# A selective-scan kernel: each broadcast load of a quad of channels cut into four loads that take every fourth partition

### Which function is being tuned?

```python
# x: (4, 512, 256); a selective scan (16 states per channel), a layernorm, a top-2-of-8 MoE with a shared expert, a layernorm
xp = einsum('bld,pd->blp', x, W_x)                       # delta_p (64), B (16), C (16)
delta = softplus(einsum('blr,dr->bld', delta_p, W_dt) + b_dt)
A_bar = exp(einsum('bld,dn->bldn', delta, -exp(A_log)))
Bx = einsum('bld,bln->bldn', delta, B_proj) * x[..., None]
# over the 512 steps l, for each of 256 channels d and 16 states n:
h = A_bar[l] * h + Bx[l];  y[l] = einsum('bdn,bn->bd', h, C[l])
x = layernorm(x + y + x * D)
# router, top 2 of 8 experts; sorted tokens through silu(x@w1a)*(x@w1b) @ w2, plus a shared expert; layernorm
```

### What does the change do?

One load of `[16 states, 8 channels, 4 x 512]` becomes four loads. Load j (0 to 3) takes channels j and j + 4 of all 16 states, and so every fourth partition from j on: 32 partitions of 8 KB, 256 KB. All four add to the same semaphore, and the engine that uses the tile waits for 64 instead of 16 counts. Bytes, rows of 8 KB, tiles and the conditions for issuing are the same.

```diff
         def wide_is_in(eng, what, k):
 
-            eng.wait_ge(wide_in[what][k % RING], 16 * ((k - (NQ, 1)[what]) // RING + 1))
+            eng.wait_ge(wide_in[what][k % RING], 64 * ((k - (NQ, 1)[what]) // RING + 1))
...
-                sp.dma_start(wide[what][k % RING][:, :, :].rearrange("p q l -> p (q l)"),
-                             dd_d[b, what, c // 4, c % 4].rearrange("c q l -> c (q l)").unsqueeze(0)
-                             .to_broadcast([NS, GC, 4 * L])).then_inc(wide_in[what][k % RING], 16)
+
+                rows = dd_d[b, what, c // 4, c % 4].rearrange("c q l -> c (q l)")
+                for j in range(4):
+                    sp.dma_start(wide[what][k % RING][j::4, :, :].rearrange("p q l -> p (q l)"),
+                                 rows[j::4, :].unsqueeze(0).to_broadcast([NS, 2, 4 * L])
+                                 ).then_inc(wide_in[what][k % RING], 16)
```

### Where does the old version spend its time?

How to read it: one execution, slowest core, us unless ns; L and a number is a source line. 1 busy time by engine, 2 the same in 40 slices (tenths; PEclk the granted TensorE clock), 3 DMA queues, 4 the chain that set the end, 5 groups by cost and what they waited for, 6 DMA issues and landing times.

```text
span 641.3 us, 8118 instructions
## 1 busy us (share of the span) xinstructions
PE 505.5 (79%) x2150; PEld 339.8 (53%) x2150; DVE 406.6 (63%) x567; ACT 240.8 (38%) x405; POOL 295.7 (46%) x260
## 2 busy tenths in 40 slices
PE   5787671574987938779577999899999999999910
PEld 1322120132534625456344778788888888888710
DVE  0677774899899898997989678823333333333204
ACT  3624642571346713344333343422232222322203
POOL 0463792964697555974449232013333222223324
PEclk9555556678899977978879999999999999999965
DMA  2597459999999998999963854623333333332245
GB/s 84 132 277 239 98 146 238 238 239 258 267 265 235 232 263 200 258 242 226 295 141 116 336 206 120 193 34 54 55 50 51 53 57 51 51 51 42 25 90 197
DMA packets 39915, 102.63 MB, mean 160 GB/s; under 512 B 10033, under 2 KB 26417, under 8 KB 31537
## 3 DMA queue, kind: packets, MB, share of 16 engines
q1 hardware_dynamic: 32720, 92.77, 55.2%
q0 software_dynamic: 7152, 9.34, 9.2%
HBM read 84.89 MB, written 18.52 MB: 161 GB/s over the span
## 4 chain that ended last, share of the span: by engine, by line
PE 37%; POOL 4%; DMA 3%; issue 3%; DVE 2%; ACT 1%; POOLq 0%; DVEq 0%; ACTq 0%
PE bank L623 16%; PE bank L643 10%; PE bank L536 4%; PE bank L547 3%; PE bank L633 2%; DMA acc_rows<-ob,lst 2%; POOL hc L1238 2%; PE bank L606 1%; POOL slots L1219 1%; POOL fin_rs L1171 1%; DMA fin<-acc_rows 1%; PE bank L484 0%; ACT w L804 0%; DVE wide_dx L882 0%; ACT xe L708 0%
## 5 line engine op out<-in xcount | busy, mean ns | idle before, releaser
L1238 POOL TENSOR_TENSOR hc<-h,cc 128x512 f32<-128x512 f32 x128 | 161.3, 1276 | 105.7 <-DVE h L899 71.2
L899 DVE TENSOR_TENSOR_SCAN h<-bank,wide_dx 128x512 f32<-128x512 f32 x128 | 151.9, 1212 | 20.3 <-ACT bank L771 16.9
L1259 POOL DMA_INDIRECT acc_rows<-ob,lst x39 | 60.9, 1560 | 168.8 <-ACT ob L844 159.0
L623 PE MATMUL bank<-w,xbT 128*128 x468 | 117.3, 400 | 1.5 <-DVE ab L1121 0.9
L623 PEld LDWEIGHTS bank<-w,xbT 128*128 128x128 f32 x468 | 85.1, 188 | 18.5 <-issue 2.0
L771 ACT ACTIVATE bank<-wide_delta,aneg 128x512 f32<-128x512 f32 x96 | 64.3, 690 | 47.2 <-DVE h L899 39.2
L882 DVE TENSOR_TENSOR wide_dx<-wide_dx,bank 128x2048 f32<-128x2048 f32 x31 | 70.4, 2272 | 13.1 <-DMA wide_dx<-delta_rows 12.8
L643 PE MATMUL bank<-w,aT 128*128 x312 | 73.8, 379 | 1.7 <-DVE aT L1127 1.7
L1121 DVE TENSOR_TENSOR ab<-bank,sg 128x512 f32<-128x512 f32 x39 | 27.0, 691 | 74.6 <-PE bank L623 71.4
L536 PE MATMUL bank<-xhi,wg_hi 128*128 128x512 f32 x128 | 48.9, 466 | 25.3 <-DVE act L981 19.9
L547 PE MATMUL bank<-wd,act 128*128 128x256 f32 x256 | 62.5, 399 | 8.0 <-DVE sums L1001 6.3
(11 more groups left out here) (149 smaller groups left out, 592.2 us busy)
## 6 DMA issues: line engine op xcount, KB each, us to landing
wide_dx<-delta_rows SPq DMA_DIRECT2D x31, 1024.0 KB, 12.7
wide_delta<-delta_rows SPq DMA_DIRECT2D x24, 1024.0 KB, 12.3
w<-in_w SPq DMA_DIRECT2D x6, 1024.0 KB, 8.0
xb<-slots SPq DMA_DIRECT2D x39, 128.0 KB, 2.1
w_raw<-in_w SPq DMA_DIRECT2D x8, 512.0 KB, 5.3
xT<-in_xT SPq DMA_DIRECT2D x4, 512.0 KB, 5.6
delta_rows<-lnt SPq DMA_DIRECT2D x32, 64.0 KB, 5.8
wg_raw<-in_wgu SPq DMA_DIRECT2D x1, 2048.0 KB, 12.0
```

What stands on the lines that cost most here:

```text
L623: mm = nc.tensor.matmul(dst[i % 2][:, :], xbT[:, i % 2, x, k, :], w1_flat[:, ds(base + ((w * DT + k) * 2 + half) * INTER, INTER)], start=( ...
L899: nc.vector.tensor_tensor_scan(out=h[:, n % 4, :], data0=da[(NG * b + n) % 3][:, :], data1=wide[1][(NG * b + n) // 4 % RING][:, n % 4, :], ...
L1238: po.tensor_tensor(out=hc[:, n % 8, :], in0=h[:, n % 4, :], in1=cc[:, b % 2, :], op=ALU.mult).then_inc(hc_ready, 1)
L1259: po.indirect_dma_start(out=acc_d, in_=ob[:, i % 2, :], in_offset=None, compute_op=ALU.add, out_offset=bass.IndirectOffsetOnAxis(ap=lst[:, ...
```

### How long did it take before?

| what | value |
|---|---|
| median of 3 runs | 641.58 us (641.38 to 643.66) |
| the profiled execution's own time | 643.12 us |
| its span in the profile | 641.3 us |
| VectorE busy | 406.6 us (63%) |
| TensorE busy | 505.5 us (79%) |
| ScalarE, GpSimd busy | 240.8 us (38%), 295.7 us (46%) |
| loads of `wide_dx`, `wide_delta` | 31 and 24, 1024 KB each |

### Did it help?

Change in run time: -0.8%.

| | before | after |
|---|---|---|
| median of 20 runs, us | 642.02 (638.02 to 644.25) | 638.73 (630.55 to 642.01) |
| ratio, after to before | | 0.992, 95% interval 0.9893 to 0.9946 |
| span of the profiled execution, us | 641.3 | 639.3 |

The kernel became faster by 0.5% to 0.8%, in the range of the prediction and close to its 638.1 us. The ratio of 0.992 leaves out runs more than 1.5% above the fastest of the same kernel, six of the 20 after the change (the profiled one among them) and none before, while with all runs the quotient of the medians is 0.995, a gain of 3.3 us (95% interval of the quotient 0.991 to 0.997, by resampling the runs). How much was gained, 3.3 or about 5 us, stays open; that the kernel became faster does not.

What follows compares the result with a forecast made beforehand. VectorE was taken as nearest to a limit in the scan, DMA nearly as tight, with only VectorE's load waits on the path. Taking 2.4 and 1.1 us off them gave 641.6 - 3.5 = 638.1 us, range 633 to 644.

Steps and rivals of the forecast that it cites:

- Where the time could change: Scan stage: only VectorE's three waits for loads, 12.8 us in total, lie on the path to the end.
- The long wait: VectorE's 10.7 us wait where the second batch row begins, its first loads issued together; to lose 2.4 us.
- The two small waits: VectorE's other two waits for loads in the scan, 2.1 us together; half, 1.1 us, was to come off.
- the outcome that the prediction held almost as likely: Whole kernel: a time within 0.5% of before, chance 0.39, against 0.45 for faster.
- The cost of more issues: SyncE: three more issues per load, about 0.51 us each; the first pair's 3.1 us should run beside queued transfers.
- Faster loads elsewhere: Scan loads that VectorE does not wait for: landing faster only lengthens the slack.
- The rival, that the order does not matter: Scan loads: 3.1 us of issue added to the long wait, later loads about 1.5 us later, about 646 us; slower 0.16.

### Why was the prediction right?

The kernel became faster by 0.5% (medians 642.02 and 638.73 us) to 0.8% (ratio 0.992, interval 0.9893 to 0.9946), because the loads that spread delta and delta times x over the partitions moved 296 GB/s instead of 238 while VectorE waited for them (from 93 to 123 us), at the start of the second batch row. VectorE's waits for such a load fell from 12.8 to 8.3 us in total.

- *Where the time could change.* The prediction said that, though the DMA engines are nearly as tight as VectorE, only three waits of VectorE with 12.8 us lie on the path. That was right. With the change made for nothing but the six loads at the start of the second batch row, and single loads elsewhere, the ratio was 0.9918 (0.9883 to 0.9952), that of the whole change.
- *The long wait.* It was to lose half of the gap between a spreading load (12.7 us to land) and a weight load of the same size (8.0), 2.4 us. It lost 2.38 (10.66 to 8.28). No row gave a reason for the half, and the single loads took anything from 7.0 to 27.5 us to land, so that the size came out was luck. The rate explains it better. From the issue of the first of the six loads to the start of VectorE's multiply it took 105.71 - 91.79 = 13.92 us before and 103.47 - 91.90 = 11.57 after; 13.92 x 238 / 296 is 11.2. With only these six loads cut it took 12.24, so one profile gives the size to some 0.7 us.
- *The two small waits.* They were to lose 1.1 of 2.1 us and vanished altogether, so 4.5 us of waits went where 3.5 had been summed up. Not all of that stayed. VectorE's multiplies of the second batch row start 2.2, 4.0, 3.0 and 3.2 us earlier than before, and from the fourth on the lead stays at 3.2 to 3.3 us up to the last (341.91 and 338.66 us). Between the second and the third, VectorE waits 0.70 us for decays from ScalarE and 0.20 us for TensorE, which it did not before. The sum was near the gain because these two misses go opposite ways. The 3.2 us agree with the 3.3 us between the medians, and the ratio of 0.992 would be 5.1 us. By the medians the result lies at the edge of the outcome that the prediction held almost as likely, a time within 0.5%.
- *The cost of more issues.* The extra issues were to run beside transfers already queued. A load's issue grew from 0.51 to 2.42 us, 1.9 us more and not the 3 x 0.51 = 1.5 of the forecast; for the first pair 3.8 us. It stayed hidden, as said: with as many issues, but at 233 GB/s (each load inside one half of the partitions), VectorE's multiply came 13.9 us behind the first issue, as with single loads at 238.
- *Faster loads elsewhere.* They were to lengthen the slack only, and did. Between 180 and 260 us the DMA share fell from 0.98 to 0.85, VectorE was busy 73.65 and 73.70 of 80 us, and its lead did not move.
- *The rival, that the order does not matter.* It fell. With four loads of 32 neighbouring partitions each, the same in number, size, source and semaphores, the rate was 220 GB/s, the waits 15.3 us, the ratio 1.0021 (0.9986 to 1.0057). With four loads that each stay in one half of the partitions, but take every second, it was 233 GB/s, 13.6 us, 1.0002 (0.9969 to 1.0035). So neither cutting nor a stride brings the gain; the choice of the partitions that one load writes does. That rival was also priced too high, with about 646 us, 4.4 more than before: without the better order, the four loads took 644.5 and 642.5 us, where the kernel before took 643.1 in the same series.
- *What is shown of the mechanism, and what is not.* The two runs above differ from the changed kernel in nothing but the destination, so the choice of the destination's partitions sets the rate. Why it does is not shown. Two loads of every second partition gave 281 GB/s, between one load and four, which fits that the writes should change often between a state's lower and upper four partitions; but there the number of loads changed as well, and its time (ratio 0.9979, 0.994 to 1.0018) leaves open whether the kernel gained. A single load in the new order was not tried, as a destination takes its partitions with one step. The Trainium skill ("SBUF — State Buffer", Door 1: the DMA port swizzle) says that four neighbouring partitions share a port and that partitions 0 to 63 have 8 of the 16 ports, with about 218 GB/s at most. By that map each load of the runs at 220 and 233 GB/s stays in 8 ports, and each load of the change, at 296, reaches all 16; that agrees in direction, though both rates lie above 218. But by the same map the single load of before reaches all 16 ports too, and it moved 238. So the number of ports that a load reaches does not explain the gain over the single load. Which partitions are written at the same moment may explain it, but the traces don't show which DMA engine wrote which partition.

### What carries over to other kernels?

When many partitions are filled from a broadcast source and the DMA engines are busy all the time, compare the rate in that window with that of other orders of the same writes: here four loads of every fourth partition gave 296 GB/s against 238 of one load in plain order. Then ask whether anything waits for these loads. Here only six of 55 were worth anything, those at a start for which nothing had been loaded ahead, and a quarter more rate was worth 0.5% to 0.8% of the kernel.

### What did the runs show of the hardware that had not been expected?

The first batch row took a different time in different profiled executions, and TensorE's granted clock went with it. These are the windows from 0 to 20, 20 to 40 and 40 to 60 us (busy time of TensorE, its weight loads, VectorE, ScalarE, GpSimd; clock, DMA share, GB/s), first of the kernel before, then of the one with four loads of neighbouring partitions:

```profile
0.00:20.00 20.00, 8.81 (x14) 2.90 (x15) 2.51 (x10) 9.79 (x16) 0.19 (x4) 0.87 0.23 67
20.00:40.00 20.00, 16.39 (x34) 5.83 (x32) 16.85 (x16) 7.92 (x14) 12.31 (x10) 0.50 0.87 211
40.00:60.00 20.00, 18.66 (x45) 5.18 (x42) 12.12 (x10) 6.70 (x11) 8.94 (x8) 0.50 0.91 275
```

```profile
0.00:20.00 20.00, 11.18 (x12) 3.28 (x12) 0.99 (x8) 8.36 (x14) 0.19 (x4) 1.00 0.21 67
20.00:40.00 20.00, 15.59 (x30) 6.46 (x34) 16.81 (x18) 9.45 (x16) 10.75 (x9) 1.00 0.78 184
40.00:60.00 20.00, 15.98 (x60) 4.82 (x56) 18.75 (x14) 11.41 (x18) 13.25 (x12) 0.77 1.02 274
```

At 1.2 GHz (0.50) TensorE is busy 18.66 of the 20 us from 40 to 60 us and VectorE only 12.12; where 2.4 GHz (1.00) had been granted up to 40 us and 0.77 of it on average in the next 20, VectorE is busy 18.75 of them. TensorE had been busy 8.81 us of the first 20 us before, and 11.18 us in the other. The first of the six loads at the start of the second batch row was issued at 91.79 us in the one and at 85.93 us in the other. The two kernels differ only in the scan's loads, the first of which is issued at 22.9 and 24.5 us, and the clocks differ before that, so the difference in the loads can hardly have caused the 5.9 us; what did is not shown. The kernel with two loads of every second partition went the second way too (clock 1.00 up to 40 us, first issue at 87.92 us); the other profiled ones went the first. This is more than the whole effect of the change. Between two profiles the start of the second batch row is therefore best measured from its own first issue, as above, and not from the start of the span.
